# Two weight loads moved from the start of the last layer into the attention before it, and a shorter run of filling products

**Trace summary.** The page is one execution under the profiler, slowest core; times in us unless marked ns, Lnnn a source line. Parts: engine busy times, 40 slices in busy tenths (PEclk is TensorE's granted clock), DMA queues, the critical chain, the costliest instruction groups (busy, mean ns, idle before and its releaser), DMA issues. The chain is left out here.

```text
span 1727.1 us, 26636 instructions
## 1 busy us (share of the span) xinstructions
PE 1658.7 (96%) x8648; PEld 832.9 (48%) x8648; DVE 1071.3 (62%) x2232; ACT 846.9 (49%) x1653; POOL 746.2 (43%) x669
## 2 busy tenths in 40 slices
PE   9899999999999999999999967999999999998998
PEld 6333333333334554788888833333333333336664
DVE  5887888778875773222222267788787787863221
ACT  1377767776663331222222210666666767653543
POOL 5847565756102776111111157766766643000000
PEclk9899999999999999999999988999999999998999
DMA  7454555355317201899999677888777745204000
GB/s 203 78 94 104 112 113 104 84 110 101 59 32 262 96 22 32 285 349 348 350 350 353 227 221 129 152 167 147 151 156 157 137 93 100 64 13 159 0 0 12
DMA packets 121215, 247.27 MB, mean 143 GB/s; under 512 B 24467, under 2 KB 25875, under 8 KB 120725
## 3 DMA queue, kind: packets, MB, share of 16 engines
q1 hardware_dynamic: 90804, 186.21, 41.0%
q0 software_dynamic: 20480, 42.04, 11.9%
q10 hardware_dynamic: 9824, 17.70, 2.9%
HBM read 153.05 MB, written 40.47 MB: 112 GB/s over the span
## 5 line engine op out<-in xcount | busy, mean ns | idle before, releaser
L849 DVE TENSOR_REDUCE a1mx<-a1sc 128x1 f32<-128x512 f32 x512 | 331.6, 683 | 94.2 <-PE a1sc L601 93.1
L849 DVE TENSOR_REDUCE a0mx<-a0sc 128x1 f32<-128x512 f32 x512 | 327.9, 683 | 80.5 <-PE a0sc L601 80.0
L788 ACT ACTIVATE a1probs<-a1st 128x512 f32<-128x512 f32 x512 | 277.6, 594 | 149.3 <-PE a1st L622 146.3
L788 ACT ACTIVATE a0probs<-a0st 128x512 f32<-128x512 f32 x512 | 277.6, 594 | 149.1 <-PE a0st L622 146.7
L1333 PEld LDWEIGHTS m0up<-m0gxT,m0w 128*128 128x128 f32 x1536 | 181.4, 192 | 31.6 <-issue 31.4
L1333 PE MATMUL m0up<-m0gxT,m0w 128*128 128x128 f32 x1536 | 182.0, 275 | 1.6 <-ACT m0gxT L1398 1.6
L1578 POOL DMA_INDIRECT m0gx<-token_rows,m0tokens x64 | 61.0, 954 | 238.3 <-PE m0tp L1312 227.8
L636 PE MATMUL a1o_ps<-a1probs,a1vz 128*32 128x512 f32 x1024 | 138.1, 612 | 0.2 <-ACT a1probs L788 0.2
L636 PE MATMUL a0o_ps<-a0probs,a0vz 128*32 128x512 f32 x1024 | 138.1, 612 | 0.2 <-ACT a0probs L788 0.2
L622 PE MATMUL a1st<-a1qst,a1kst 49*128 49x512 f32 x512 | 130.5, 503 | 7.3 <-DMA a1qst<-a1mrow 7.2
L622 PE MATMUL a0st<-a0qst,a0kst 49*128 49x512 f32 x512 | 130.2, 502 | 5.5 <-DMA a0qst<-a0mrow 5.5
(11 more groups left out here) (273 smaller groups left out, 2604.9 us busy)
## 6 DMA issues: line engine op xcount, KB each, us to landing
m0w<-in_gate_up SPq DMA_DIRECT2D x64, 768.0 KB, 6.2
m0w<-in_down SPq DMA_DIRECT2D x64, 256.0 KB, 6.7
expert_rows<-m0eo ACTq DMA_DIRECT2D x64, 256.0 KB, 7.1
a0kst<-a0halves SPq DMA_DIRECT2D x96, 128.0 KB, 4.4
a1kst<-a1halves SPq DMA_DIRECT2D x96, 128.0 KB
a0qst<-a0halves SPq DMA_DIRECT2D x93, 128.0 KB, 4.5
a1qst<-a1halves SPq DMA_DIRECT2D x93, 128.0 KB
m0w<-in_down SPq DMA_DIRECT2D x64, 128.0 KB, 8.4
```

The source lines that it names most:

```text
L788: nc.scalar.activation(probs[g % PROBS][:, 2 * pair + e, :], st[:, n % BANKS, :], ACT.Exp, scale=scale).then_inc(exp_set, 1)
L849: dve.tensor_reduce(mx[q % 2][:, col:col + 1], sc[:, sc_use[gs, j] % BANKS, :], AX.X, ALU.max, negate=True).then_inc(max_set, 1)
```

**Timings so far.**

| | before |
|---|---|
| time, median of 3 runs | 1728.37 us |
| the profiled execution's own time | 1728.89 us |
| span of its records | 1727.1 us |
| TensorE (PE) busy | 1658.7 us, 96% of the span |
| VectorE (DVE) busy | 1071.3 us, 62% |
| ScalarE (ACT) busy | 846.9 us, 49% |
| granted TensorE clock, mean over the span | 0.983 of full speed |

**Computes.**

```python
x = x + L0_xattn(layernorm(x), ctx)     # 16 heads of 16 channels, rotary
x = x + L0_ffn(layernorm(x))            # 64 experts, top 6, and a shared expert
x = x + L1_xattn(layernorm(x), ctx)     # 16 heads of 16 channels
x = x + L1_ffn(layernorm(x))

def L1_ffn(x, w1, w3, w2, wr):          # w1, w3, w2: 512 x 512; wr: 8 x 512
    xr = x.reshape(-1, 512)
    routes_k, indices_k = top_k(softmax(xr @ wr.T), 2)
    gates = routes_k / sum(routes_k)
    h = silu(xr @ w1.T)
    h = silu(h @ w3.T)
    h = h @ w2.T
    out = zeros_like(xr)
    for k in range(2):
        out = out.at[indices_k[:, k]].add(gates[:, k:k + 1] * h)
    return out
```

**Patch.**

`wr` and `w1` get buffers that are allocated before the second attention; their loads are issued by SyncE in step 0 of that attention's last batch, and count on a semaphore `firsts_in`. `routed_sum` then loads w3 and w2 alone. In both attentions `keep_warm` between the two halves of the last projection makes nine products of 512 columns rather than twelve.

```diff
@@ attention, on SyncE
                     if (b, s) == (1, 0) and "gate_w" in dram:
 
                         sp.dma_start(mem["gate_w"][:], dram["gate_w"]).then_inc(mem["gate_in"], 16)
+                    if (b, s) == (B - 1, 0) and collected:
+
+                        for name in ("wr", "w1"):
+                            sp.dma_start(mem[name][:], dram[name]).then_inc(mem["firsts_in"], 16)
                     if s == 1 and b >= 1:
                         store_values(QUADS * b - 1)
@@ attention, on TensorE
             for c in range(CT):
                 if c == 1:
-                    keep_warm(st[:, 1, :], 12, N)
+                    keep_warm(st[:, 1, :], 9, N)
                 for t in range(CT):
                     product(f"o{t}", B - 1, (misc, st[:, 0, :])[t], c)
@@ routed_sum
-        w1, w3, w2 = (sb(n, [128, KT, N], F32) for n in ("w1", "w3", "w2"))
-        wr = sb("wr", [128, KT, R_N], F32)
+        w1, wr = mem["w1"], mem["wr"]
+        w3, w2 = (sb(n, [128, KT, N], F32) for n in ("w3", "w2"))
...
-            for n, t, name in ((0, wr, "wr"), (0, w1, "w1"), (1, w3, "w3"), (1, w2, "w2")):
-                sp.dma_start(t[:], d[name]).then_inc(weights_in[n], 16)
+            for t, name in ((w3, "w3"), (w2, "w2")):
+                sp.dma_start(t[:], d[name]).then_inc(weights_in, 16)
...
                 if kt == 1:
 
-                    pe.wait_ge(weights_in[1], 32)
+                    pe.wait_ge(weights_in, 32)
...
             turn(0, 0, 0)
 
-            pe.wait_ge(weights_in[0], 32)
+            pe.wait_ge(mem["firsts_in"], 32)
@@ program
+        mem["w1"] = ctx.enter_context(nc.sbuf_tensor("w1", [128, KT, N], F32))
+        mem["wr"] = ctx.enter_context(nc.sbuf_tensor("wr", [128, KT, R_N], F32))
```

More of the change, by code:

```diff
@@ L1627, in routed_sum @@
         acc = pb("acc", [R_N, N], F32)
-        weights_in = [sem(f"weights_in{n}") for n in range(2)]
+        weights_in = sem("weights_in")
         xl_set, turned, xT_set = sem("xl_set"), sem("turned"), sem("xT_set")
@@ L1848, in program @@
         }
-        for name in ("passed", "moments_chain", "made", "gate_in"):
+        for name in ("passed", "moments_chain", "made", "gate_in", "firsts_in"):
             mem[name] = ctx.enter_context(nc.semaphore(name))
@@ L1858, in program @@
         mixture(nc, d, X, mem, norms["m0"])
-        attention(nc, "a1", layers[1], X, mem, 0.25, Collected(nc, ctx, X, mem), True, norms["a1"], norms["m1"])
+        mem["w1"] = ctx.enter_context(nc.sbuf_tensor("w1", [128, KT, N], F32))
+        mem["wr"] = ctx.enter_context(nc.sbuf_tensor("wr", [128, KT, R_N], F32))
+        attention(nc, "a1", layers[1] | {k: d[k] for k in ("w1", "wr")}, X, mem, 0.25, Collected(nc, ctx, X, mem), True, norms["a1"], norms["m1"])
         routed_sum(nc, d, X, mem, norms["m1"], out)
```

**Estimate beforehand.** Where the change acts, TensorE was taken to set the time, standing still or doing unused work. Savings of 5.2 + 4.0 + 2.3 = 11.5 us gave 1717.0 us, 8 times in 10 between 1714.5 and 1720.5.

**Outcome.** New time over old: 0.9936, so faster.

The changed kernel takes 1717.57 us (median of 4 runs, 1716.98 to 1723.62), the kernel before 1728.57 us (median of 4, 1728.25 to 1730.45). The ratio is 0.9936, with a 95% interval of 0.9916 to 0.9956: 11.0 us less, between 7.6 and 14.5 us.

The account below looks back on a forecast made before the run.

Parts of the forecast that it names:

- third term: Start of the last layer: without the wait the granted clock mostly holds, worth 2.3 us, at about 0.6; otherwise 1719 us.
- The filling: Both ends of attention: three filling products fewer save 2.6 us each, 5.2 us, if the last values land in time.
- The wait for the first matrix: Start of the last layer: the copied first tile waits for the first matrix's load; weights already there save 4.0 us.
- The clock: Last layer's first tile: products take 6.00 us against 3.67 in the next; a mostly held clock saves 2.3 us.
- The load does no harm where it went: Second attention: the moved load competes with little there, and the other two matrices are wanted only in the second tile.
- The strongest way to a slower kernel: Early load delays row maxima 5.3 us in two head quads, values land late, clock falls after first attention: about 1737 us.

**Why the prediction was right.**

The prediction was 1717.0 us, with a range of 1714.5 to 1720.5; 1717.57 us were measured. The main cause is that three stretches of TensorE's own path became shorter and that nothing behind them took the time back: the two ends of attention by 2.57 us each, since three filling products fewer ran ahead of products whose data had already landed, and the start of the last layer by 5.43 us: 3.9 us since its first product no longer waits for a weight load, and 1.5 us since the clock was low for a shorter time. That is 10.57 us by the traces, where the medians differ by 11.0. The rest of the last layer is as long as before, 156.09 against 156.03 us.

That the sum came so close owes something to luck. Its third term had two branches, 2.3 us back if the clock held (0.6) and nothing back if it fell (1719 us in all); neither came about. The clock fell, and 1.5 us came back. The trace is of the longest of the four executions, and what the clock did at this border in the other three is not known.

- **The filling, forecast at 5.2 us:** 5.14 us. The forecast rested on the values landing before nine products end, and allowed 2.3 us from the end of the copies' issue in the second attention. They do land, with little to spare. TensorE could use them 1.8 us after that (1546.40 to 1548.16 us in the trace with six products); the forecast counted two copies on ScalarE's queue and left out two more that SyncE issues from the same moment, which changed nothing here. That it is little to spare shows so: with six products in place of nine TensorE waited 1.63 and 1.90 us for that DMA, and the two ends came out only 0.72 and 0.45 us shorter than with nine. With the nine products alone, put into the kernel before, the ends were 2.58 and 2.57 us shorter, too, though that kernel's median was only 3.2 us less (1724.46 us, between 1.9 and 5.2 us less).
- **The wait for the first matrix, forecast at 4.0 us:** 3.9 us. Before, the first tile's logits began 4.04 us after the copied tile was ready; after, 0.15 us. With the loads moved alone and twelve fillings (1723.16 us, 4.5 us less), the start of the last layer was 4.19 us shorter and the ends of attention unchanged, so the two savings are separate and add up in the traces. By the medians of the two edits alone they add up to 7.6 us, at the lower end of the interval for the whole change, 7.6 to 14.5 us.
- **The clock, forecast to mostly hold, worth 2.3 us:** this is the step that was mis-sized, and its mechanism came out otherwise. The clock fell. TensorE still pauses at the stage's border: after its last dense products it runs four transposes and nothing else for 3.3 us (1555.0 to 1558.3). In the profiled execution the clock fell at about 1559.4, 4.4 us after the last dense product and just as the products with the first matrix began; before, it fell 3.5 us after it (1554.9 to 1558.4), while TensorE stood still. It was low for about 3.4 us instead of 10.2. The products with the first matrix took 5.32 us instead of 6.00 (0.7 us less), and the logits, which the forecast had left out, 1.03 instead of 1.87 us (0.8 us less): 1.5 us together, not 2.3. It isn't a fixed sum either. With the same code at the border, but twelve fillings ahead of it, the clock was low for about 6.8 us and only 0.3 us of the first tile came back (4.19 us less 3.9 us of wait); with the old code at the border and nine fillings it was low for 6.8 us too, and the products with the first matrix were 1.0 us shorter though the wait for the weights was still there. With TensorE kept busy across the border the clock held and a further 1.63 us went (8.91 to 7.28), with the DMA engines as busy, which shows that the clock was what remained. That is by the trace: the time, 1716.94 us, can't be told from 1717.57.
- **The load does no harm where it went:** as forecast. It landed about 7 us before the next row maxima were issued, TensorE had no new wait there, and from the row maxima ahead of the load to the filling it took 62.22 us, 62.23 before. The strongest way to a slower kernel, the row maxima held up, thus did not happen. Nor did the clock fall right at the end of the first attention: it was 1.00 from 526 to 540 us, and the mixture's first products took the time of before. In the trace of the change it did fall a little later, from about 542.2 to 545.6, where eight records of the shared expert's products took 5.38 us and 3.68 before. None of the other five traces shows that, three of them with nine fillings or six, so it is not shown to come from the change.

The Trainium skill (TensorE: Matmul & The Clock Gate, Part 1) says of the rise from the low clock that the point at which it comes varies from run to run. No kernel was traced twice here, so the traces can't show that as such. They show something near it: the same code at the same border gave 3.4 us at the low clock in the trace with nine fillings ahead of it and 6.8 us in the one with twelve.

**What to carry to other kernels.**

A load that a stage needs first can be issued in a quiet part of the stage before, if its buffer is allocated there; what it saves is the time from the moment its consumer's other operand is ready to the moment it lands (here 3.9 us), not the length of the transfer (5.3 us). Filling work in a wait is on the path as soon as it outlasts what is waited for, and its right amount is read from the landing: here nine products end 0.45 to 0.72 us too late, and six leave 1.6 to 1.9 us idle. A shorter pause need not keep the clock up: here TensorE's pause with its four transposes went from 7.2 us (1554.9 to 1562.05) to 3.3 us, and the clock fell all the same; it held when work filled the pause. What a fallen clock costs is better forecast as a range.

**What the runs showed of the hardware that was not expected.**

With the same pause in the same code the granted clock fell at different points: with the loads moved and nine fillings about 4.4 us after the last dense products had ended (1555.0 to 1559.4), with twelve fillings about 2.4 us after (1557.2 to 1559.6). It stayed low for about 3.4 us with nine and with six fillings, 6.8 us with the loads moved alone and with nine fillings alone, and 10.2 us in the kernel before. A wait of 1.63 or 1.90 us, ahead of the last four records of the projection, did not lower it at once: with six fillings the clock was at 1.00 from 526 to 560 us, behind the first attention's wait, and until about 1554.0 in the second, 5.9 us after that wait had ended.
